# Self-attention by query tile, with a written-out order for every engine, in a two-block transformer kernel

## Chip, cores, metric

One Trainium2 chip, all eight cores, one program on each. Two cores share one of the four sequences: core 2b + g computes the 256 query rows of half g of sequence b. The time of a run is that of its slowest core, in microseconds of the device. No data passes between cores; each core computes keys and values for both halves of its sequence itself.

## What is computed

Two transformer blocks in float32 on x (4, 512, 256), with a context (4, 64, 192) and 16 heads of 16. Cut to what matters:

```python
# block 0: cross-attention to the context, then an MLP
xn, yn = layernorm(x), layernorm(ctx)
q, k, v = xn @ Wq, *split(yn @ Wkv, 2)
x = x + softmax(q k^T / 4) v @ Wproj + bproj
x = x + gelu(layernorm(x) @ W1 + b1) @ W2 + b2
# block 1: self-attention, cross-attention, gated MLP; every weight w goes through
#   delta = (max(w) - min(w)) / 255; wq = clip(round(w / delta) + zp, 0, 255); w = (wq - zp) * delta
h = layernorm(x);  x = softmax((h q1)(h k1)^T / 4) (h v1) @ o1 + x
h = layernorm(x);  x = softmax((h q2)(ctx k2)^T / 4) (ctx v2) @ o2 + x
a, b = split(layernorm(x) @ ff1, 2);  x = (a * gelu(b)) @ ff2 + x
```

## The kernel before

**Stages.** A core holds its sequence in two halves, b = 0 (its own 256 rows) and b = 1 (the other 256, needed for the keys and values of self-attention). For both it does the first cross-attention ("xa") and the first MLP (mlp0, down0), then keys and values; for its own half alone come self-attention ("sa"), the second cross-attention ("xb") and the gated MLP (mlp1, down1). A half has T = 2 query tiles of 128 rows. Beside this the weights of block 1 are quantized: their extremes (stats:n, VectorE, L1737 and L1738; ext and spread, TensorE; scal, GpSimd and VectorE), then integers in two steps (level:n on ScalarE, L1455; int:n on GpSimd, L1006), and q1 and k1 spread wide (wide, ScalarE).

**Tasks and their order.** The program is a list of tasks, each a few instructions on one engine. A name says stage, place and indices: `max:sa:g:qd:t` is the maximum for key half g, head quad qd, query tile t. Here the tasks of b = 1 bear a prime ('). `graph` states each task's duration and what it depends on; `order` runs a plan over the four compute engines and takes at every step the most urgent task (the longest way to the end, plus the numbers of the table `FAVOR`). Each engine then executes its tasks strictly in that order and waits by semaphores. The same plan gives out the eight PSUM banks. Where the plan has a gap on TensorE, `order` puts in "warm" transposes of the identity into a free bank (L1072), which keep TensorE active; each is two records in the trace.

**Loads.** x, vec, the biases and most weights go on SP's queue in the order of `FIRST`; the context, "kv" (Wkv, 512 KB) and "q" (Wq, 256 KB) go on ScalarE's queue (L1345, L1348). ck:xa and cv:xa are the context's keys and values (k and v columns of "kv"), q:xa:0 the queries of b = 0.

**Layer norms.** Of a norm n (a1, a3, b1, b2, b3), ln takes the moments, lz makes the normalized rows, lt transposes them and applies scale and shift, lh rounds to the high part and ll makes the low part (float32 products are split into two or three float32r ones); lb adds the bias of the next projection to x. A stage's two feature halves are drained by ScalarE and VectorE, one each, except for those in `BY_ACT`, which ScalarE does alone.

**Self-attention.** q and k lie in stacks of 64 rows per head (high and low parts and the maximum), so a product of 64-row weights in two row halves of the array gives two heads' scores exactly. First max (L1167, drained by VectorE with a maximum, L1629) for both key halves, all quads, both tiles: 16 of 1024 scores a row. neg:sa:qd then combines the maxima of quad qd over key halves and query tiles, transposes them and puts them into q_stack (nstack). After it, for each quad and key tile kt, exp:sa (L1208, four products of 256 query columns, ScalarE's exponential L1478 of 1024 a row) and val:sa (L1246, four column-tiled products of 32 columns, 256 wide, two records each). A quad's sum over four key tiles lies in one bank, which pv:sa:qd copies out. Then out1 (transpose to rows, division by the sums), out2 (transpose back), out3 (projection and residual), per query tile:

```python
for qd in range(4):                                  # neg:sa:qd, all of g, t
    for kt in range(KT): exp:sa:qd:kt, val:sa:qd:kt  # 256 queries, one key tile
    pv:sa:qd
for t in range(T): out1, out2, out3:sa:t             # after the last pv
```

## Time and profile before

| what | value |
|---|---|
| time, median of 3 runs | 163.26 us (163.26 to 163.55) |
| time of the profiled execution | 162.91 us |
| its span, slowest core (6) | 161.1 us (cores: 157.9 to 161.1) |
| PE busy, matmul / weight loads | 149.2 us (93%) / 123.9 us |
| DVE, ACT, POOL busy | 117.4 (73%), 99.6 (62%), 69.9 us (43%) |
| fillers (L1072) within PE | 26.8 us, 182 records |
| chain that ended last | PE 58%, DVE 18%, POOL 9%, DMA 6% |

The span runs from the first to the last instruction of the slowest core; the run's own time is 1.8 us longer. PE is TensorE, DVE VectorE, ACT ScalarE, POOL GpSimd, SP SyncE. A float32 matrix product is two records, a float32r one or a transpose is one (a filler counts two). PE's busy share includes the fillers, so 93% doesn't say that it works all the time; the stages have to be looked at one by one.

### The profile page before, as it was taken

To read this page: it belongs to the slowest core of one execution; us is meant where nothing else is said; L and a number is where in the kernel's file an instruction comes from. 1 tells how busy PE (TensorE), PEld (TensorE's weight loads), DVE (VectorE), ACT (ScalarE), POOL (GpSimd) and SP (SyncE) were. 2 spreads that over 40 slices of the span, in tenths; PEclk is the share of its full clock that TensorE was granted. 3 is DMA by queue.
4 is the path that set the end of the run, shared out by engine and by line. 5 is a ranking of instruction groups with operands and counts; after the bars stand their busy time and mean duration, and the time that the engine had idled before them with its cause. 6 is when DMAs were issued, how large, how long until landed. Compare 5 with 4: busy or idle time off the path is not lost.

```text
span 161.1 us, 3608 instructions; the slowest of 8 cores (157.9 to 161.1 us)
## 1 busy us (share of the span) xinstructions
PE 149.2 (93%) x1308; PEld 123.9 (77%) x1308; DVE 117.4 (73%) x262; ACT 99.6 (62%) x185; POOL 69.9 (43%) x132
## 2 busy tenths in 40 slices
PE   6859999999999998999989798999999999999992
PEld 6747755665899898999978685656589888899991
DVE  6743599989998999877999998882036650583862
ACT  2230127658556749999997167699825998524850
POOL 7302000899558889987354000000066995033000
PEclk9985799999999999999999999999999999999999
DMA  4899999940000000000000000000000000000001
GB/s 129 150 347 327 301 294 296 356 207 10 0 0 4 2 0 4 0 0 0 0 4 2 0 4 0 0 0 4 4 0 0 2 4 0 4 0 0 0 6 65
DMA packets 3025, 10.18 MB, mean 63 GB/s; under 512 B 448, under 2 KB 1344, under 8 KB 2368
## 3 DMA queue, kind: packets, MB, share of 16 engines
q1 hardware_dynamic: 2560, 9.07, 17.6%
q10 hardware_dynamic: 448, 0.88, 2.5%
q8 instruction: 11, 0.18, 0.5%
q14 instruction: 6, 0.05, 0.1%
HBM read 9.69 MB, written 0.26 MB: 62 GB/s over the span
## 4 chain that ended last, share of the span: by engine, by line
PE 58%; DVE 18%; POOL 9%; DMA 6%; issue 4%; ACT 2%; ACTq 1%; DVEq 0%; POOLq 0%
PE banks L1062 20%; PE banks L1072 8%; DMA w<-in_w_dram 6%; DVE negmax_of L1629 5%; PE banks L1246 5%; PE banks L1312 4%; PE banks L1208 4%; POOL hid_lo L999 4%; PE banks L1180 3%; PE banks L1233 3%; PE banks L1336 2%; DVE ext L1737 2%; DVE ext L1738 2%; POOL xs L985 2%; PE banks L1167 2%
## 5 line engine op out<-in xcount | busy, mean ns | idle before, releaser
L1072 PE MATMUL banks<-ident 128*128 128x128 f32 x182 | 26.8, 290 | 1.6 <-POOL ident L943 1.6
L1072 PEld LDWEIGHTS banks<-ident 128*128 128x128 f32 x182 | 23.8, 201 | 4.0 <-issue 1.6
L1629 DVE TENSOR_REDUCE negmax_of<-banks 128x4 f32<-128x1024 f32 x16 | 19.0, 1219 | 0.8 <-PE banks L1167 0.4
L1478 ACT ACTIVATE probs<-banks 128x1024 f32<-128x1024 f32 x16 | 15.4, 1034 | 3.0 <-PE banks L1208 3.0
L993 POOL TENSOR_TENSOR w_lo<-w,w_hi 128x512 fp32r<-128x512 f32 x8 | 10.0, 1277 | 14.8 <-ACT w_hi L1365 14.8
L985 POOL TENSOR_TENSOR xs<-xs,rows 128x256 f32<-128x256 f32 x16 | 11.4, 735 | 8.0 <-DVE lo_b L1603 5.4
L1024 POOL TENSOR_TENSOR qs<-extremes 128x8 f32<-128x8 f32 (+1 forms) x2 | 0.4, 200 | 30.5 <-DVE extremes L1755 30.5
L1738 DVE TENSOR_REDUCE ext<-raw 128x1 f32<-128x512 f32 (+1 forms) x20 | 13.5, 675 | 0.0
L1737 DVE TENSOR_REDUCE ext<-raw 128x1 f32<-128x512 f32 (+1 forms) x20 | 13.4, 670 | 0.0
L999 POOL TENSOR_TENSOR hid_lo<-hid,hid_hi 128x256 fp32r<-128x256 f32 x16 | 11.6, 753 | 0.0
L1494 ACT ACTIVATE hid<-banks,vec 128x256 f32<-128x256 f32 x16 | 7.5, 471 | 4.0 <-PE banks L1062 4.0
L1312 PE MATMUL banks<-w_hi,hid_hi 128*128 128x256 f32 x32 | 9.3, 290 | 0.5 <-POOL hid_lo L999 0.5
L1006 POOL TENSOR_SCALAR ints<-lev_kv,qs 128x512 fp32r<-128x512 int16 x12 | 9.1, 768 | 1.1 <-ACT lev_kv L1455 1.1
L1062 PE MATMUL banks<-hi_a,w_hi 128*128 128x256 f32 x32 | 9.6, 299 | 0.0
L1455 ACT ACTIVATE lev_kv<-raw,qs 128x512 int16<-128x512 f32 x12 | 8.0, 712 | 2.5 <-POOL qs L1055 2.5
L1246 PE MATMUL banks<-probs,vx 128*32 128x256 f32 x128 | 9.2, 387 | 0.0
L1062 PE MATMUL banks<-hi_a,w_lo 128*128 128x256 f32 x32 | 9.1, 283 | 0.0
L1062 PE MATMUL banks<-lo_a,w_hi 128*128 128x256 f32 x32 | 9.0, 283 | 0.0
L1312 PE MATMUL banks<-w_lo,hid_hi 128*128 128x256 f32 x32 | 9.0, 283 | 0.0
L1312 PE MATMUL banks<-w_hi,hid_lo 128*128 128x256 f32 x32 | 9.0, 282 | 0.0
L1062 PE MATMUL banks<-hi_b,wide_k 128*128 128x256 f32 x32 | 8.3, 295 | 0.5 <-DVE negmax_of L1629 0.5
L954 POOL TENSOR_SCALAR vareps<-meanvar 128x2 f32<-128x2 f32 (+1 forms) x10 | 2.1, 209 | 14.0 <-DVE meanvar L1585 13.6
(222 smaller groups left out, 434.5 us busy)
## 6 DMA issues: line engine op xcount, KB each, us to landing
raw<-in_w_dram SPq DMA_DIRECT2D x3, 1024.0 KB, 25.4
raw<-in_w_dram SPq DMA_DIRECT2D x4, 512.0 KB, 13.1
w<-in_w_dram SPq DMA_DIRECT2D x2, 1024.0 KB, 20.5
rows<-in_rows_dram SPq DMA_DIRECT2D x1, 640.0 KB, 21.5
xs<-in_x_dram SPq DMA_DIRECT2D x2, 256.0 KB, 5.2
w<-in_w_dram ACTq DMA_DIRECT2D x1, 512.0 KB, 8.7
w<-in_w_dram SPq DMA_DIRECT2D x1, 256.0 KB, 8.7
w<-in_w_dram ACTq DMA_DIRECT2D x1, 256.0 KB, 10.0
```

The costliest lines, as they stand in the source:

```text
L985: nc.gpsimd.tensor_tensor(xs[:, T * b + t, :], xs[:, T * b + t, :], rows[:, r, :], ALU.add).then_inc(S(f"biased{b}"), 1)
L993: nc.gpsimd.tensor_tensor(w_lo[:, o:o + ROUND], raw, w_hi[:, o:o + ROUND].bitcast(F32), ALU.subtract).then_inc(S("w_split"), 1)
L999: nc.gpsimd.tensor_tensor(hid0_lo[b][:, m, :], hid0[b][:, m, :], hid0_hi[b][:, m, :].bitcast(F32), ALU.subtract).then_inc(S("hid0_lo"), 1)
L1006: nc.gpsimd.tensor_scalar(ints1[:, o:o + ROUND], levels(int(rest[0])), qs[:, 4, i:i + 1], qs[:, 3, i:i + 1], ALU.min, ALU.max).then_inc(S( ...
L1062: last = nc.tensor.matmul(out_, lhs, rhs, start=(i == 0), stop=(i == len(pairs) - 1))
L1072: nc.tensor.matmul(o[:, 0:WARM_N], ident[:], ident[:, 0:WARM_N], start=True, stop=True)
L1246: mm = nc.tensor.matmul(bank(pv)[VW * j:VW * j + VW, 0:Q], vx[:, kt, h * VS:h * VS + VW], probs[:, (KT * qd + kt) % NP, j % 2 * 2 + j // 2 ...
L1312: mm = nc.tensor.matmul(o[:, t * D:t * D + D], lhs, rhs, start=(m == 0 and t == 0 and i == 0), stop=(m == M - 1 and i == 2), skip_group_ch ...
L1478: nc.scalar.activation(dst, o, ACT.Exp, scale=SCALE).then_inc(release(key), 1)
L1629: nc.vector.tensor_reduce(negmax_of[:, g, t, 4 * qd:4 * qd + 4].rearrange("p (h par) -> p par h", par=2), o.rearrange("p par (h k) -> p pa ...
L1737: nc.vector.tensor_reduce(ext[0:p_, c_max:c_max + 1], raw, AX.X, ALU.max).then_inc(S(which), 1)
L1738: nc.vector.tensor_reduce(ext[0:p_, c_min:c_min + 1], raw, AX.X, ALU.min, negate=True).then_inc(S(which), 1)
```

## The change

**Self-attention by query tile.** neg, exp, val and pv get the tile as first index. neg:sa:t:h combines the maxima of tile t for the two quads of half h. An exp unit `exp:sa:t:qd:kp` covers one query tile and two key tiles: eight products of 128 query columns instead of four of 256, with the same 1024 scores a row for ScalarE. A val unit has eight products of 128 columns (16 records) in place of four of 256 (eight). A bank holds a tile's two quads; pv:sa:t:h copies it. out1:sa:t waits for the two pv of its tile alone.

**Order.** `FAVOR` and the rule of urgency are gone; a table `SEQUENCE` holds the order of the tasks on PE, ACT, DVE and POOL word for word. Banks and fillers are still given out by `order`. There are 85 filler transposes in place of 91: 17 before the first maximum of xa as before, then 11 (21 before) up to mlp0, none in the first MLP as before, 19 (none) up to the first exp:sa, none (4) to the last val:sa, and 38 (49) up to mlp1.

**Loads.** "kv" becomes "k0" and "v0", 96 rows of 2 KB each (192 KB), on ScalarE's queue; "q" moves to SP's, third, ahead of x1. The biases ("rows") come before w1_0, w1 before w1_1, and w1_5 last.

**Split between the engines.** `BY_ACT` gains lt:b1, q:xa and out2:xa, so VectorE no longer drains half of these. Of the four stackings of the maxima ScalarE does one (two before). A chunk's maximum and minimum (stats) are separate tasks. The start of the exponential's table load and the masks of VectorE are placed in the order; the roundings level:8 to level:17, which stood behind out2:sa on ScalarE, stand ahead of it.

```diff
-FIRST = ("x0", "ctx", "vec", "kv", "q", "x1", "proj", "w1_2", "w1_0", "w1_5", "w1_3", "w2", "w1_1", "rows", "w1",
-         "w1_6", "w1_4")
+FIRST = ("x0", "ctx", "vec", "k0", "q", "v0", "x1", "proj", "w1_2", "rows", "w1_0", "w2", "w1_3", "w1", "w1_1",
+         "w1_6", "w1_4", "w1_5")
-BY_ACT = ["out2:sa"]
+BY_ACT = ["lt:b1", "q:xa", "out2:xa", "out2:sa"]
-BY_ACT_QUEUE = ("ctx", "kv", "q")
+BY_ACT_QUEUE = ("ctx", "k0", "v0")
...
-FAVOR = {
...
+SEQUENCE = {
+    PE: """
+        ctx:xb ctx:xa lt:a1:0 ck:xa q:xa:0 cv:xa max:xa:1:0 max:xa:1:1 max:xa:0:1 max:xa:0:0 lt:a1:0' kq:xa:0:0:0
...
+        exp:sa:1:3:0 val:sa:1:1:1 val:sa:1:2:0 exp:sa:1:3:1 out1:sa:0 val:sa:1:2:1 val:sa:1:3:0 val:sa:1:3:1 out2:sa:0
...
                 elif name == "exp" and rest[0] == "sa":
-                    qd, kt = int(rest[1]), int(rest[2])
-                    drained(pe, (f"neg:sa:{qd}", 0))
-                    o = claim(pe, key)
-                    for h2 in range(2):
-                        for par in range(2):
-                            r, hp = 64 * par, 2 * qd + h2
-                            mm = nc.tensor.matmul(o[:, par, h2 * Q:h2 * Q + Q],
-                                                  k_stack[r:r + ST, hp, kt * 128:kt * 128 + 128],
-                                                  q_stack[r:r + ST, hp, :], start=True, stop=True, tile_position=(r, 0))
+                    t, qd, kp = (int(n) for n in rest[1:])
+                    drained(pe, (f"neg:sa:{t}:{qd // 2}", 0))
+                    o = claim(pe, key)
+                    for k2 in range(2):
+                        for h2 in range(2):
+                            for par in range(2):
+                                r, hp, a, kt = 64 * par, 2 * qd + h2, (2 * k2 + h2) * 128, 2 * kp + k2
+                                mm = nc.tensor.matmul(o[:, par, a:a + 128], k_stack[r:r + ST, hp, kt * 128:kt * 128 + 128],
+                                                      q_stack[r:r + ST, hp, t * 128:t * 128 + 128], start=True, stop=True,
+                                                      tile_position=(r, 0))
...
+                    u, a = 8 * t + 2 * qd + kp, qd % 2 * 128
+                    for k2 in range(2):
+                        kt = 2 * kp + k2
+                        for j in range(4):
+                            h = 4 * qd + j
+                            mm = nc.tensor.matmul(bank(pv)[VW * j:VW * j + VW, a:a + 128], vx[:, kt, h * VS:h * VS + VW],
+                                                  probs[:, u % NP, j % 2, 2 * k2 + j // 2, :], start=(kt == 0),
+                                                  stop=(kt == KT - 1), tile_position=(0, VW * j))
...
-            for what in ("kv", "q"):
+            for what in ("k0", "v0"):
                 o, n = OFF0[what], W0[what][0] * W0[what][1]
-                act.dma_start(w0[:, o:o + n], w0_in[:, o:o + n]).then_inc(S(f"{what}_loaded"), 16)
+                act.dma_start(w0[0:CK, o:o + n], w0_in[0:CK, o:o + n]).then_inc(S(f"{what}_loaded"), 16)
```

**What it moves, 1: VectorE from the first keys and queries to the first combination of maxima** (k_stack and q_stack: the second step of their evacuation; L1629, now L1642: the maxima; L1649 and L1651, now L1663 and L1665: the combination, neg). Before:

```order
L1616 SCALAR_TENSOR_TENSOR k_stack<-banks,units,k_stack 128x2x256 x2
L1590 TENSOR_SCALAR rowz_b_64<-xs,meanvar_113,rstd_117 128x256 x2
L1616 SCALAR_TENSOR_TENSOR q_stack<-banks,coefs,q_stack 128x512 x2
L1596 TENSOR_SCALAR full_b_65<-banks,vec 128x256
L1629 TENSOR_REDUCE negmax_of<-banks 128x2x2 x2
L1609 CAST hi_b_66<-full_b_65 128x256
L1603 TENSOR_TENSOR lo_b_67<-full_b_65,hi_b_66 128x256 x2
L1629 TENSOR_REDUCE negmax_of<-banks 128x2x2 x2
L1616 SCALAR_TENSOR_TENSOR q_stack<-banks,coefs,q_stack 128x512 x2
L1616 SCALAR_TENSOR_TENSOR k_stack<-banks,units,k_stack 128x2x256 x3
L1629 TENSOR_REDUCE negmax_of<-banks 128x2x2 x3
L1649 TENSOR_TENSOR negmax_sa_94<-negmax_of 128x2x4
```

and now, from the third evacuation of q on:

```order
L1629 SCALAR_TENSOR_TENSOR q_stack<-banks,coefs,q_stack 128x512 x3
L1629 SCALAR_TENSOR_TENSOR k_stack<-banks,units,k_stack 128x2x256
L1642 TENSOR_REDUCE negmax_of<-banks 128x2x2
L1629 SCALAR_TENSOR_TENSOR k_stack<-banks,units,k_stack 128x2x256
L1642 TENSOR_REDUCE negmax_of<-banks 128x2x2
L1580 TENSOR_TENSOR kcb_xb<-banks,mask 128x256 x2
L1616 TENSOR_TENSOR lo_b_67<-full_b_65,hi_b_66 128x256 x2
L1629 SCALAR_TENSOR_TENSOR k_stack<-banks,units,k_stack 128x2x256
L1642 TENSOR_REDUCE negmax_of<-banks 128x2x2 x4
L1629 SCALAR_TENSOR_TENSOR k_stack<-banks,units,k_stack 128x2x256 x2
L1642 TENSOR_REDUCE negmax_of<-banks 128x2x2 x3
L1663 TENSOR_TENSOR negmax_sa_94<-negmax_of 128x8
```

Nine maxima stand ahead of the first combination in place of seven, and the drain of lt:b1' (full_b_65) and its rounding (hi_b_66) are no longer VectorE's; the context's keys for xb (kcb_xb), which stood behind it, now stand ahead of it.

**2: TensorE from the last exp units to the norm after self-attention** (o_sa: out1; o_rows_sa: out2; ints_59 with o_t_sa: out3; rowz_b_164: lt:b2; ident alone: fillers). Before:

```order
L1208 MATMUL banks<-q_stack,k_stack 128x256 x4
L1246 MATMUL banks<-probs,vx 32x256 x20
L1113 MATMUL banks<-ident,prods 128x24
L1246 MATMUL banks<-probs,vx 32x256 x4
L1072 MATMUL banks<-ident 128x128 x3
L1271 MATMUL banks<-ident,o_sa 128x128 x8
L1072 MATMUL banks<-ident 128x128 x2
L1280 MATMUL banks<-ident,o_rows_sa 128x128 x2
L1072 MATMUL banks<-ident 128x128
L1280 MATMUL banks<-ident,o_rows_sa 128x128 x2
L1062 MATMUL banks<-ints_59,o_t_sa 128x256 x4
L1072 MATMUL banks<-ident 128x128 x9
```

and now:

```order
L1213 MATMUL banks<-q_stack,k_stack 128x128 x8
L1278 MATMUL banks<-ident,o_sa 128x128 x4
L1253 MATMUL banks<-probs,vx 32x128 x24
L1287 MATMUL banks<-ident,o_rows_sa 128x128 x2
L1077 MATMUL banks<-ident 128x128
L1278 MATMUL banks<-ident,o_sa 128x128 x4
L1067 MATMUL banks<-ints_59,o_t_sa 128x256 x2
L1287 MATMUL banks<-ident,o_rows_sa 128x128 x2
L1077 MATMUL banks<-ident 128x128 x3
L1067 MATMUL banks<-ints_59,o_t_sa 128x256 x2
L1077 MATMUL banks<-ident 128x128 x3
L1126 MATMUL banks<-ident,rowz_b_164 128x128 x2
```

Tile 0's out1 has moved ahead of the last three value units, and its out2 and out3 alternate with tile 1's; fifteen fillers stood between the last value product and the norm's transposes, seven do now.

## Rows read from the trace of the kernel before

**Rows 1.** The list of cores: each core, its span, its mean clock.

```profile
core 3: 157.9 us, clock 1.000
...
core 6: 161.1 us, clock 0.979
```

**Rows 2.** Windows, core 6: length, busy (x) PE PEld DVE ACT POOL, PEclk, DMA.

```profile
0.00:18.13 18.13, 13.85 (x63) 11.32 (x63) 9.47 (x35) 3.59 (x7) 5.73 (x19) 0.81 0.86 242
18.13:46.03 27.90, 26.59 (x242) 19.39 (x241) 25.82 (x55) 15.86 (x31) 13.58 (x14) 1.00 0.58 192
46.03:73.09 27.06, 26.29 (x212) 25.59 (x211) 24.06 (x49) 20.70 (x44) 24.00 (x48) 1.00 0.01 2
73.09:95.30 22.21, 20.59 (x167) 18.02 (x166) 21.25 (x34) 16.35 (x25) 7.92 (x10) 1.00 0.01 2
95.30:117.10 21.80, 21.25 (x248) 12.73 (x247) 13.36 (x26) 17.98 (x22) 0.13 (x1) 1.00 0.01 2
117.10:146.16 29.06, 28.84 (x296) 25.32 (x293) 15.95 (x47) 18.11 (x41) 17.12 (x39) 1.00 0.01 1
```

**Rows 3.** The last of these windows, fillers (L1072) alone: PE, PEld.

```profile
117.10:146.16 29.06, 13.32 (x98) 12.25 (x98) 1.00 0.01 1
```

**Rows 4.** The chain of waits of core 6: start us, us, what.

```profile
2.60 10.00 DMA w<-in_w_dram
...
12.74 5.46 PE banks L1062 x12
```

**Rows 5.** The loads of x by SP's queue (L919).

```profile
L919 SPq DMA_DIRECT2D xs<-in_x_dram x2: 427/432/437, 0.7 to 1.7; - x2
...
DMA to landing us min/median/max: 3.2/5.2/7.3
```

**Rows 6.** A window of core 6 in the opening, columns as in rows 2.

```profile
12.00:14.00 2.00, 1.64 (x5) 1.30 (x5) 1.27 (x4) 0.00 (x0) 0.19 (x1) 0.50 1.07 399
```

**Rows 7.** The chain of waits of core 3.

```profile
12.09 2.83 PE banks L1062 x12
```

**Rows 8.** Groups by line and form: busy us, mean ns; DVE, ACT, PE.

```profile
L1629 DVE TENSOR_REDUCE negmax_of<-banks 128x4 f32<-128x1024 f32 x16 | 19.0, 1219 | 0.8 <-PE banks L1167 0.4
...
L1616 DVE SCALAR_TENSOR_TENSOR k_stack<-banks,units,k_stack 128x512 fp32r<-128x512 f32 x8 | 5.7, 743 | 0.0
...
L1737 DVE TENSOR_REDUCE ext<-raw 128x1 f32<-128x512 f32 x18 | 12.1, 670 | 0.0
...
L1621 DVE COPY qx_xa<-banks 128x256 f32<-128x256 f32 x2 | 0.8, 420 | 2.8 <-PE banks L1062 2.8
...
L1455 ACT ACTIVATE lev_kv<-raw,qs 128x512 int16<-128x512 f32 x12 | 8.0, 712 | 2.5 <-POOL qs L1055 2.5
...
L1062 PE MATMUL banks<-w,o_t_xa 128*128 128x256 f32 x16 | 4.3, 390 | 0.3 <-issue 0.3
```

**Rows 9.** The chain of waits of core 6, further on.

```profile
27.98 0.59 PE banks L1261 x16
...
111.47 0.67 PE banks L1208 x8
112.14 0.57 PE banks L1246 x8
112.70 0.43 PE banks L1208 x4
...
122.19 2.01 PE banks L1072 x18
...
135.73 1.22 PE banks L1261 x64
```

**Rows 10.** The timeline of ACT in the softmax part.

```profile
104.52 11.26 ACT L1478 ACTIVATE probs<-banks 128x1024 f32<-128x1024 f32 x12 [0.27 <-PE banks L1208]
```

**Rows 11.** The timeline of PE in xb: start us, us, what.

```profile
132.36 0.44 PE L1233 MATMUL banks<-qx_xb,kcb_xb 64*128 64x128 f32 x4
...
132.70 0.44 PE L1233 MATMUL banks<-qx_xb,kcb_xb 64*128 64x128 f32 x4
```

More of the change, by code:

```diff
@@ L369, in mlp0 @@
         return [add(DVE_, f"acc0:{t}", b, dve_us(D), [(PE, f"down0:{M - 1}", b), (POOL_, "lb:a3:0", b)],
-                    free=[("acc0", b)]) for t in range(T)]
+                    free=[("acc0", b)], behind=[(DVE_, f"acc0:{t - 1}", b)] if t else []) for t in range(T)]
     def keys(b, low):
@@ L383, in self_attention @@
     def self_attention():
-        maxima = [f"max:sa:{g_}:{qd}:{t}" for g_ in range(G) for qd in range(4) for t in range(T)]
+        maxima = [f"max:sa:{g_}:{qd}:{t}" for g_ in range(G) for t in range(T) for qd in range(4)]
         for i, st in enumerate(maxima):
@@ L414, in mlp1 @@
+        return outputs("sa", 0, [[(ACT_, f"pv:sa:{t}:{h}", 0) for h in range(2)] for t in range(T)])
     def mlp1(low):
@@ L450, in graph @@
     return g.tasks
-def small(k):
-    name, *rest = k[1].split(":")
-    n = int(rest[0]) if rest and rest[0].isdigit() else 0
-    return (n < QSMALL if name in ("stats", "level", "int") else n == 0 if name in ("ext", "spread", "scal") else True)
-def of_first(k):
-    return k[1].startswith("max:sa:0") or k[2] == 0 and stage(k[1]) in (
-        "ln:b1", "lz:b1", "lt:b1", "lh:b1", "ll:b1", "q:sa", "k:sa")
-def urgency(tasks):
-    after = {k: [] for k in tasks}
-    for k, t in tasks.items():
-        for d in t[2] + t[5]:
-            after[d].append(k)
-    far = {}
-    for k in reversed(topological(tasks)):
-        us, lat = tasks[k][:2]
-        far[k] = us + max((far[a] + (0.0 if k[0] == a[0] in IN_ORDER else lat) for a in after[k]), default=lat)
-    return far
-def topological(tasks):
-    done, out = set(), []
-    def visit(k):
-        if k not in done:
-            done.add(k)
-            for d in tasks[k][2] + tasks[k][5]:
-                visit(d)
-            out.append(k)
-    for k in tasks:
-        visit(k)
-    return out
 IN_ORDER = (PE,)
@@ L505 @@
 HALF_ROWS = ("max", "exp", "kq", "val:x")
-WINDOW = 0.16
-BEHIND, LATE, LATEST = 5.1, 81.4, 153.4
-FAVOR = {
-    "acc0": -26, "acc1": 2, "ck:xa": 91, "ck:xb": -17, "ctx:xa": 23, "ctx:xb": 46, "ctxa": -59, "ctxz": 20,
-    "cv:xa": 1, "cv:xb": -7, "down0": -1, "down1": -10, "exp:xa": -5, "ext": 43, "first": -1, "hhi": 10, "hlo": -68,
[3 rows of a table removed]
-    "lz:b2": -4, "max:xa": -9, "max:xb": 84, "neg:sa": 4, "neg:xa": -15, "neg:xb": -10, "nlow:xa": 18, "nlow:xb": -96,
-    "nstack:sa": -5, "out1:sa": -54, "out1:xa": 57, "out1:xb": -28, "out2:sa": -57, "out2:xa": -2, "out3:sa": 8,
-    "out3:xb": -10, "pv:sa": -11, "q:sa": -18, "q:xa": -3, "q:xb": 56, "scal": 1, "set:neg": 13, "set:vx": -16,
-    "spread": -4, "stats": -24, "table:exp": -3, "table:gelu": -5, "v:sa": -31, "val:sa": -47, "val:xb": -29,
-    "whi": 41, "wide:k1": -11, "wide:q1": -15, "wlo": -3}
@@ L545, in order @@
     bank_at, where, finish, out = [0.0] * 8, {}, {}, []
-    left = dict(tasks)
     def banks(claim, now):
@@ L598, in order @@
             us += now - start
-        ready.remove(k)
-        del left[k]
         if eng == PE:
@@ L632, in order @@
                 bank_at[where[c]] = max(finish[f_] for f_ in freeing[c])
-        for a in after[k]:
-            missing[a] -= 1
-            if not missing[a]:
-                ready.add(a)
     out.sort(key=lambda s_: s_[0])
@@ L1099, in _ @@
                     wait_weights(pe, w)
-                    product(o[:, 0:D], [(ctx_t[inst][:, kt, :], weight(w, kt, a, D, CK)) for kt in range(2)]).then_inc(
+                    product(o[:, 0:D], [(ctx_t[inst][:, kt, :], weight(w, kt, 0, D, CK)) for kt in range(2)]).then_inc(
                         done(key), 1)
@@ L1235, in _ @@
                 elif name == "val" and rest[0] == "sa":
-                    qd, kt = int(rest[1]), int(rest[2])
-                    pv = (f"pv:sa:{qd}", 0)
-                    last = kt == KT - 1
-                    if kt == 0:
+                    t, qd, kp = (int(n) for n in rest[1:])
+                    pv = (f"pv:sa:{t}:{qd // 2}", 0)
+                    if kp == 0 and qd % 2 == 0:
                         claim(pe, pv)
@@ L1456, in _ @@
                 elif name == "nstack":
-                    qd = int(rest[1])
-                    key = (f"neg:sa:{qd}", 0)
+                    t, h = int(rest[1]), int(rest[2])
+                    key = (f"neg:sa:{t}:{h}", 0)
                     o = filled(act, key)
```

333 lines of the change are left out of this document (201 added, 132 removed), and 3 rows, old and new, of the table FAVOR.

## The prediction

> **What bounds the kernel now.** The list of cores comes first: the time is that of the slowest core, number 6, at 161.1 us, while core 3 does the same work in 157.9 [rows 1]. The windows of core 6 [rows 2], cut where the program's stages begin, say who is full in each. In the opening (to 18.13) the granted clock of TensorE averages 0.81 and nobody is full. In the first cross-attention (to 46.03) VectorE is busy 25.82 of 27.90 us. In the first MLP (to 73.09) TensorE is busy 26.29 of 27.06 us. Up to self-attention's first exponential (to 95.30) VectorE is busy 21.25 of 22.21 us; in the softmax part (to 117.10) TensorE 21.25 of 21.80. From there to 146.16 TensorE counts as 28.84 us busy, but 98 of its records, 13.32 us, are filler transposes of the identity (L1072) that stand for waiting [rows 3]. So four stages are bound by an engine, and two, the opening and the stretch after self-attention, by latency. The rest, mlp1 and down1, is full and not touched.
>
> **The opening.** The chain of waits begins with a load of w0, issued at 2.60 and landed at 12.60, and goes from there into q:xa:0 and cv:xa, 5.46 us of TensorE [rows 4]. That load is "q", second on ScalarE's queue behind "kv", of which ck:xa needs half. On SP's queue x1 is third: issued at 1.7 it takes 7.3 us [rows 5], so it lands at 9.0. TensorE has idled before these products and then runs at clock 0.50, the 1.2 GHz level [rows 6]. On core 3, whose mean clock is 1.000 [rows 1], the same twelve records take 2.83 us, not 5.46 [rows 7]: the clock cost core 6 2.6 us. After the change q is third on SP's queue, in x1's place, and k0 alone (192 KB on 96 rows) is what ck:xa waits for. I take q landed and the other inputs of q:xa:0 ready at 10.8 in place of 12.74: 1.9 us gained. ScalarE's half of lt:a1:0 is then the last of them, an estimate: its first table load, which ran early, now waits with ctx:xa for the context. Bounds 0.6 and 2.9; the latter if all is ready soon after 9.0. With less idling before the products the clock should mostly stay up; of the 2.6 us I count 1.8 (bounds 0 and 2.6). **Opening: -3.7.**
>
> **First cross-attention.** VectorE loses q:xa and out2:xa to ScalarE: in this stage one copy of each, 0.42 us apiece (L1621 is the row; out2:xa's has its shape [rows 8]). Ahead of lt:a3 stand 18 halves of the weight statistics as before, but one (L1737, 0.67) now comes before the first maximum; scal:0:0, some 0.2 us, comes in. 0.84 + 0.67 - 0.2 = 1.3. ScalarE is busy 15.86 of 27.90 us [rows 2], so the copies cost nothing there; without that room they would cost their 0.4 us each again. The other bound is the loads' new order: if a statistic waits for its weights, in front of a maximum, the gain is gone. **-1.3** (0 to -2).
>
> **First MLP.** Eight of the sixteen records of out3:xa (4.3 us for sixteen [rows 8], so 2.1) are those of the second key half; they stood between the groups of mlp0 and now stand ahead of it, where TensorE waits for the split of lo_a. Part of them overlapped; I take **-1.5** (0 to -2.1). What it leans on is GpSimd, busy 24.00 of 27.06 us [rows 2], which makes the low halves: where one is late, TensorE waits and the gain goes.
>
> **Up to the first exponential.** This is the price of going by query tile: neg:sa:0:0 wants the maxima of two quads over both key halves, and VectorE now has nine maxima ahead of it instead of seven (1.22 each, L1629) and ten evacuations of q and k instead of nine (0.74, L1616) [rows 8]: 3.2 us. Less two instructions of lt:b1' that ScalarE takes, of the width of the 0.42 us copies: 2.4. ScalarE also gets eight roundings more (level:n, L1455, 0.71 each [rows 8]) between its own evacuations: 16.35 [rows 2] + 5.7 = 22 of some 24.6 us. **+2.4** (bounds +1.5, and +4.5 if its queue holds the evacuations back).
>
> **The softmax part.** A unit is four products of 256 columns (exp) and eight records of value products. Two exp units in a row take 0.67 us, one behind a value unit 0.43, a value unit 0.57 [rows 9]. ScalarE did its last twelve exponentials in 11.26 us without a pause, 0.94 each [rows 10]: it set the pace, TensorE was just under. Now exp has eight products of 128 columns. The nearest rows are the second cross-attention's, with 64-row weights and 128 columns: a group of four records and one of two in 0.34 us, from 132.36 to 132.70 [rows 11]. That is 0.057 a record, 0.46 for eight, and 0.1 for coming from a value unit (0.43 against 0.33): 0.55. Value records double in number and halve in width: sixteen took 0.59 us at 256 columns, 64 took 1.22 at 128 [rows 9], 0.305 for sixteen; so a unit stays at 0.57. Before, sixteen units of 0.38 + 0.57 left 6.6 of the 21.8 us for other things; k:sa:3', ext:1 and four fillers, some 2.7 together by the chain's prices (0.22 a filler [rows 9]), now come before the part. So TensorE has 16 x (0.55 + 0.57) + 3.9 = 21.8 us. So TensorE replaces ScalarE as the bound and the part keeps its length: **0** (-2 to +1.9, see the rivals). Inside it a wait appears after the fourth exp unit: neg:sa:0:1 stands behind four more maxima and two evacuations on VectorE, 6.4 us after neg:sa:0:0, and four units last some 4.5; the fillers and maxima beside it are in the 3.9.
>
> **After self-attention.** Tile 0's out1 goes ahead of the last value products, its out2, out3 and norm run beside tile 1's, and the second cross-attention is interleaved in the same way. The fillers fall from 49 transposes to 38. Nine take 2.01 us [rows 9], so 11 give 2.4, and out1:sa:0, some 0.4, has left the stretch. **-2.8** (0 to -4: a filler tells of a planned wait only, and a real one can remain).
>
> **Sum.** -3.7 - 1.3 - 1.5 + 2.4 + 0 - 2.8 = -6.9. An order fixed on four engines gives none a choice when one term is late; for stalls of that kind I put back 0.9. The profiled execution took 162.91 us (its span is 161.1), so 156.9. It is 0.35 us under the median of the runs, 163.26; I leave 156.9 as it is.
>
> **Rivals.** (a) *The clock falls again on one core*, or q lands late: the opening gives 1.9 or less, and 158.7 to 160 come out. For it: core 6 fell, and ScalarE's table load now stands directly ahead of ctx:xa. Against: there is less to wait for. (b) *Weight loads set TensorE's pace*, not columns. By the exp rows at 256 columns a product costs 0.67 / 8 = 0.084, eight cost 0.67: 16 x 0.12 = +1.9, so 158.8. Against it speaks the 0.057 of rows 11. The Trainium skill (TensorE: Matmul & The Clock Gate, section LDWEIGHTS (loading the stationary operand)) has a load last its columns over 1.2 in ns, whatever its rows. Eight loads of 128 columns in series would be an estimated 0.85 us and the sum 161.7; rows 11 show them faster, two row halves at a time. (c) *Cost goes by the record*, in both kinds: exp as in (b), a value unit 16 x 0.071 = 1.14, another +9.1: 167.9, slower than before. The change loses from a value unit of 0.8 on. For it: the records double. Against: the two kinds of value product in rows 9. (d) *Nothing stalls* and the opening gives all, 2.9 + 2.6, with no 0.9: 154.2.
>
> **Chances.** Forecast 0.50 (its own range 155.4 to 158.4), (a) 0.20, (b) 0.10, (d) 0.12, (c) 0.08. The range 154.0 to 161.0 leaves out (c) and the ends of the others. About 0.2%, 0.33 us, is what a measurement can tell from no change. Faster 0.89; same 0.03, a tail of (a) and (b); slower 0.08, which is (c).
>
> **What would show it.** Clock 1.00 on every core and the first maximum of xa at 13.5 to 14.5; q landed before 11; mlp0 begun at 41 and k:sa at 66.5; 24 to 25 us from there to the first exp; an exp unit of 0.50 to 0.60 and a value unit of 0.57; 26 us from the last value product to mlp1. I am wrong if the softmax part exceeds 24 us, or if the stretch after it keeps its 29 us with fewer fillers.

## The result, and the profile after

The changed kernel takes **164.49 us** (median of 20 runs), the kernel before 162.96 us in 20 runs beside it: a ratio of 1.0077, 95% interval 1.0045 to 1.011. The change makes the kernel slower by about 0.8%. I had forecast 156.9 with a range of 154.0 to 161.0. (In some executions one die is slower at a lower granted clock; the ratios and the counts of cores below leave these out, and with them the profiles of e5_levels and e6_fill.) The profiled execution took 162.92 us and is one of the three fastest of the 20, so its stages show the change at its better end. Its cores (span, mean granted clock):

```profile
core 0: 158.3 us, clock 1.000
core 1: 160.4 us, clock 0.989
...
core 5: 160.7 us, clock 1.000
core 6: 160.7 us, clock 1.000
```

The windows of core 0, cut as in [rows 2]: first maximum of xa, mlp0, first key product, first exp:sa, end of val:sa, mlp1, end of down1.

```profile
13.86:40.67 26.81, 26.66 (x229) 18.46 (x229) 24.02 (x54) 16.29 (x32) 14.38 (x20) 1.00 0.74 248
40.67:67.59 26.92, 25.30 (x203) 24.37 (x203) 22.58 (x48) 22.67 (x50) 22.91 (x43) 1.00 0.00 2
67.59:94.02 26.43, 26.43 (x216) 23.67 (x214) 24.74 (x38) 21.01 (x33) 14.89 (x29) 1.00 0.01 2
94.02:115.27 21.25, 21.00 (x421) 17.39 (x420) 10.64 (x21) 17.04 (x20) 0.00 (x0) 1.00 0.01 3
115.27:141.43 26.16, 25.77 (x271) 22.26 (x267) 15.02 (x44) 11.05 (x30) 8.20 (x15) 1.00 0.01 1
141.43:155.07 13.64, 11.97 (x99) 11.59 (x97) 6.49 (x16) 7.64 (x18) 5.07 (x7) 1.00 0.01 1
```

Stage lengths, from the starts of these groups on TensorE. Behind the first cross-attention the eight cores of a profile agree within 0.4 us; of that stage the least is given (its mean over the cores is 28.1 before, 27.0 after, and 27.3, 27.1 and 26.7 in the last three), of the opening the mean over the cores. The last three columns are kernels of the next section.

| stage, us | before | forecast | after | e9_three | e10_order | e12_all |
|---|---|---|---|---|---|---|
| opening | 16.1, 16.6 (two profiles) | -3.7 | 14.75 | 13.5 | 13.6 | 13.9 |
| first cross-attention | 27.9 | -1.3 | 26.7 | 26.8 | 26.7 | 26.1 |
| first MLP | 27.0 | -1.5 | 26.9 | 26.9 | 26.5 | 25.7 |
| to the first exponential | 22.2 | +2.4 | 26.4 | 26.4 | 21.9 | 21.0 |
| softmax part | 21.8 | 0 | 21.25 | 21.25 | 24.0 | 22.4 |
| after self-attention | 29.05 | -2.8 | 26.15 | 26.15 | 26.15 | 26.45 |
| mlp1 to down1 | 7.75 | 0 | **9.6** | 7.75 | 7.75 | 7.75 |

The chain of waits of core 6, whose first number is the start in us, names most of the losses:

```profile
6.46 3.41 PE banks L1077 x16
10.41 1.28 ACT L1378
...
47.64 2.89 POOL hid_lo L1004 x4
51.57 0.92 POOL qs L1050
...
144.22 1.05 POOLq L817
145.27 2.27 POOL ints L1011 x3
```

Eight slow fillers and ScalarE's table load lie on it in the opening (before, a load of w0 [rows 4]); in the first MLP it runs through GpSimd; and at the end it runs through three integer steps, in the stretch that I had called "full and not touched". **That stretch** on core 0, ScalarE, then GpSimd:

```profile
145.21 1.02 ACT L1516 ACTIVATE hid<-banks,vec,qs 128x256 f32<-128x256 f32 x2 [2.97 <-POOL ints L1011]
```

```profile
136.65 0.19 POOL L959 TENSOR_SCALAR vareps<-meanvar 128x1 f32<-128x1 f32 x1 [8.93 <-DVE meanvar L1598]
...
141.44 1.42 POOL L990 TENSOR_TENSOR xs<-xs,rows 128x256 f32<-128x256 f32 x2 [2.50 <-DVE lo_b L1616]
142.86 2.26 POOL L1011 TENSOR_SCALAR ints<-lev_kv,qs 128x512 fp32r<-128x512 int16 x3
```

ScalarE stands 2.97 us before its first activation of mlp1. The hidden layer is written where the roundings lie, so it waits for all integer steps. The new order puts int:17 to int:19 behind lb:b3, which waits for the last low part of b3; ahead of it GpSimd has 8.93 us of nothing to do.

**VectorE and a load.** In the new order the statistic stats:1:0 stands ahead of nlow:xa:0, which TensorE's exp products need. Core 5, then core 0:

```profile
20.93 0.69 DVE L1751 TENSOR_REDUCE ext<-raw 128x1 f32<-128x512 f32 x1 [2.91 <-DMA raw<-in_w_dram]
```

```profile
18.92 0.69 DVE L1751 TENSOR_REDUCE ext<-raw 128x1 f32<-128x512 f32 x1 [1.12 <-DMA raw<-in_w_dram]
```

The load w1_0 lands when the wait ends. On core 5 the first cross-attention takes 29.3 us instead of 26.7. This core begins first of all, at 13.38, and ends among the last. The two cores with the latest openings, 16.0 and 16.3 us, don't wait and take 26.7.

**Up to the first exponential.** VectorE's groups on core 0 from the first key product to the transposes of the first combination:

```profile
L1642 DVE TENSOR_REDUCE negmax_of<-banks 128x4 f32<-128x1024 f32 x9 | 10.8, 1218 | 0.8 <-PE banks L1172 0.7
...
L1603 DVE TENSOR_SCALAR rowz_b<-xs,meanvar,rstd 128x256 f32<-128x256 f32 x2 | 1.0, 548 | 0.0
...
L1580 DVE TENSOR_TENSOR kcb_xb<-banks,mask 128x256 f32<-128x256 f32 x2 | 0.7, 414 | 0.0
```

From the first addition of acc0' to the end of the combination VectorE takes 23.4 us (67.86 to 91.24), before 19.2 (73.36 to 92.56). The difference of 4.2 is the whole growth of the stage, 22.2 to 26.4.

**The clock.** On core 1 q:xa:0 (eight records) takes 3.62 us instead of 1.95. The window of that core, with the granted clock of 0.50 in the third column from the end (the 1.2 GHz level):

```profile
12.00:14.00 2.00, 2.00 (x7) 1.55 (x6) 1.43 (x6) 0.00 (x0) 0.89 (x2) 0.50 1.06 281
```

In the profiles that are counted, every core whose q:xa:0 took over 3 us has a mean granted clock of 0.990 or less, and one other core has. So the clocks of the runs tell how often this happens: 202 of 600 cores are below 0.992 in the kernel before (its runs beside the experiments), 27 of 144 in the changed kernel. In 13 of 18 runs of the changed kernel such a core is the slowest.

**Outside the span.** In every run of the changed kernel the time is 2.1 to 2.2 us longer than the span of its slowest core; before it is 1.7 to 1.9. These 0.4 us are in all kernels with the new order, they are in no stage of the table, and no run shows what they are.

### The profile page after: what moved, and what is told of

It is laid out like the page before. It is cut to its first block, busy times and chain, and to the rows that moved or that the text cites. A ratio compares the mean times of both kernels' runs of the same rounds, so it can differ in the third digit from the quotient of the medians.

```text
span 160.7 us, 3963 instructions; the slowest of 8 cores (158.3 to 160.7 us)
## 1 busy us (share of the span) xinstructions
PE 149.9 (93%) x1488; PEld 129.1 (80%) x1488; DVE 113.0 (70%) x255; ACT 98.8 (62%) x185; POOL 71.2 (44%) x132
## 4 chain that ended last, share of the span: by engine, by line
PE 63%; POOL 14%; DVE 9%; ACT 5%; issue 3%; DMA 3%; POOLq 1%; ACTq 0%; DVEq 0%
PE banks L1067 18%; PE banks L1077 8%; PE banks L1213 5%; PE banks L1253 5%; PE banks L1238 4%; PE banks L1185 4%; POOL hid_lo L1004 4%; PE banks L1172 3%; DMA ctx_rows<-in_ctx_dram 3%; PE banks L1343 3%; POOL ints L1011 2%; PE banks L1319 2%; POOL xs L990 2%; PE banks L1268 2%; PE banks L1278 2%
## 5 line engine op out<-in xcount | busy, mean ns | idle before, releaser
L1077 PE MATMUL banks<-ident 128*128 128x128 f32 x170 | 27.6, 308 | 1.6 <-POOL ident L948 1.6
L1077 PEld LDWEIGHTS banks<-ident 128*128 128x128 f32 x170 | 24.5, 218 | 3.4 <-POOL ident L948 1.6
L1642 DVE TENSOR_REDUCE negmax_of<-banks 128x4 f32<-128x1024 f32 x16 | 19.2, 1218 | 2.7 <-PE banks L1172 2.5
L1753 DVE TENSOR_REDUCE ext<-raw 128x1 f32<-128x512 f32 (+1 forms) x20 | 13.0, 673 | 0.0
L1751 DVE TENSOR_REDUCE ext<-raw 128x1 f32<-128x512 f32 (+1 forms) x20 | 12.9, 671 | 0.0
L1213 PEld LDWEIGHTS banks<-q_stack,k_stack 64*128 64x128 f32 x128 | 8.2, 187 | 2.3 <-issue 2.1
L1213 PE MATMUL banks<-q_stack,k_stack 64*128 64x128 f32 x128 | 9.7, 278 | 0.2 <-ACT probs L1486 0.2
L1416 ACT ACTIVATE k_stack<-banks,units 128x512 fp32r<-128x512 f32 x8 | 6.2, 778 | 4.6 <-PE banks L1067 4.5
L1253 PE MATMUL banks<-probs,vx 128*32 128x128 f32 x256 | 8.9, 276 | 0.0
```

The source lines that it names most:

```text
L1077: nc.tensor.matmul(o[:, 0:WARM_N], ident[:], ident[:, 0:WARM_N], start=True, stop=True)
L1213: mm = nc.tensor.matmul(o[:, par, a:a + 128], k_stack[r:r + ST, hp, kt * 128:kt * 128 + 128], q_stack[r:r + ST, hp, t * 128:t * 128 + 128] ...
L1253: mm = nc.tensor.matmul(bank(pv)[VW * j:VW * j + VW, a:a + 128], vx[:, kt, h * VS:h * VS + VW], probs[:, u % NP, j % 2, 2 * k2 + j // 2, : ...
L1642: nc.vector.tensor_reduce(negmax_of[:, g, t, 4 * qd:4 * qd + 4].rearrange("p (h par) -> p par h", par=2), o.rearrange("p par (h k) -> p pa ...
L1751: nc.vector.tensor_reduce(ext[0:p_, c_max:c_max + 1], raw, AX.X, ALU.max).then_inc(S(which), 1)
L1753: nc.vector.tensor_reduce(ext[0:p_, c_min:c_min + 1], raw, AX.X, ALU.min, negate=True).then_inc(S(which), 1)
```

## The experiments

Ratios are to the kernel before, run on the same chip in the same session; the changed kernel itself has 1.0077. The edits are to the changed kernel.

**e1_ints**, GpSimd's order:

```diff
-        ... lb:b2:1 int:15 int:16 ln:b3:0 ln:b3:1 lb:b3:0 lb:b3:1 int:17 int:18 int:19 lb:b1:0'
+        ... lb:b2:1 int:15 int:16 int:17 int:18 int:19 ln:b3:0 ln:b3:1 lb:b3:0 lb:b3:1 lb:b1:0'
```

> Edit to the changed kernel: on GpSimd the integer steps int:17 to int:19 go ahead of ln:b3:0 instead of behind lb:b3:1; nothing else. Theory (integers late): ScalarE's first activation of mlp1 waits for all integers, since the hidden layer lies where their inputs were, and the three steps stand behind a bias addition that starts only when b3 is done. Then the stretch from the first mlp1 product to the first down1 product falls from 9.6 us on every core to 7.7 to 7.8, as in the kernel before, all stages ahead stay within 0.1 us, and the time falls by 1.9. Rival (order of the groups): the new order of mlp1 and hid (1 2 3 5 0 6 4 7) holds back down1:0; then ScalarE's first activation comes 2.5 us earlier but the stretch stays at 9 us or more, and the time falls by less than 0.6.

Measured: 7.75 us from mlp1 to down1 on all eight cores, the stages from the first MLP on otherwise unchanged; ratio 0.9959 (0.9912 to 1.0006), which is 0.0118 or 1.9 us below the changed kernel's. The first activation of mlp1 waits 0.41 us, for its product:

```profile
142.81 0.56 ACT L1516 ACTIVATE hid<-banks,vec,qs 128x256 f32<-128x256 f32 x1 [0.41 <-PE banks L1067]
```

The theory holds. The new order of mlp1's groups costs nothing.

**e2_rows** and **e3_stats**, two ways to take VectorE's wait for w1_0 away:

```diff
-FIRST = (..., "proj", "w1_2", "rows", "w1_0", "w2",
+FIRST = (..., "proj", "w1_2", "w1_0", "rows", "w2",
```

```diff
-        ... lt:a1:0' stats:1:0 stats:5:1 nlow:xa:0 stats:0:0
+        ... lt:a1:0' nlow:xa:0 stats:5:1 stats:1:0 stats:0:0
```

> Edit to the changed kernel: in the order of the loads the biases (rows, 640 KB) go behind w1_0 instead of ahead of it, so w1_0 should land some 1.9 us earlier (at 16 to 19 us instead of 17.7 to 20.9). Theory (statistic waits for its load): VectorE stands at the statistic stats:1:0 of w1_0 with nlow:xa:0 behind it, which TensorE's exp products need. Then the stretch from the first maximum of xa to the first mlp0 product falls from 26.7 to about 25.9 us on most cores and no core shows the 29.3 of core 5; the time falls by 0.8 or more. Rival (the stretch is bound elsewhere): it stays at 26.7, because after the wait VectorE, which has the same work, is the bound anyway; a core with a long stretch would still appear.

> Edit to the changed kernel: on VectorE nlow:xa:0 goes ahead of the statistics stats:1:0 and stats:5:1 instead of behind them; loads as in the changed kernel. Theory (statistic waits for its load): TensorE's group q:xa:0' to exp:xa:0:1:0 shortens from 2.0 us to about 1.2 on most cores. But the wait for w1_0 does not vanish, it is moved: stats:1:0 then stands ahead of the second half's maxima. I expect 26.0 us for the stretch from the first maximum to mlp0 on cores where w1_0 lands by 19, and 26.7 to 28 where it lands later. Rival (bound by VectorE's work): 26.7 everywhere, nothing gained.

Measured: e2_rows 1.0079 (1.0027 to 1.0131), e3_stats 1.0132 (1.0053 to 1.021). With w1_0 earlier (it lands at 13.8 to 17.2 us), seven cores have 26.7 to 26.8 us and the eighth 27.6; there is no long stage in this profile, but the 26.7 stay, and so does the time. So of the theory the wait on the outlier is right, the 25.9 is not. One profile does not show that long stages are gone: e1_ints has none over 27.7 without this edit, and e9_three has one with it. e3_stats refuted theory and rival: 27.4 to 27.5 on seven cores, 28.3 on one. nlow's own input is ready only later; moved ahead, it leaves VectorE idle 1.62 us where the statistics had filled the time:

```profile
18.90 0.48 DVE L1691 SCALAR_TENSOR_TENSOR neg_t_xa<-banks,lower,neg_t_xa 128x256 fp32r<-128x256 f32 x1 [1.62 <-ACT neg_t_xa L1435]
```

**e4_table**, ScalarE's order:

```diff
-        ctx:xa lt:a1:0 q:xa:0 cv:xa table:start lt:a1:0' ...
+        table:start ctx:xa lt:a1:0 q:xa:0 cv:xa lt:a1:0' ...
```

> Edit to the changed kernel: ScalarE's table load stands first in its order again, as in the kernel before. Theory (the load of the table lies on the opening's chain, between ctx:xa and ck:xa): ctx_t_xa is ready 1.3 us earlier; the first maximum of xa starts 0.6 to 0.9 us earlier on cores whose k0 landed by 9, and 0 to 0.5 earlier on the others, whose ck:xa waits for k0. Mean of the opening 14.75 to about 14.2. Rival (fillers and x decide): the fillers before ctx:xa and the products of lt:a1:0 end where they ended, and the opening keeps its 13.4 to 16.3 us; second rival (clock): TensorE idles differently, and its slow stretches move, so that the mean changes by more than 1 us either way.

Measured: ratio 0.9968 (0.9938 to 0.9997), mean opening 14.4. Three cores begin at 13.0 to 13.3, with ck:xa at 9.1 to 9.7 us, but two of them then take 28.7 and 30.6 us for the first cross-attention, waiting 1.76 and 3.11 us for w1_0. The time fell by more than the 0.5 us that I expected of the mean opening, from a ratio of 1.0077 to 0.9968; fewer falls of the clock would fit it (8 of 80 cores below 0.992), but no run isolates them. In the changed kernel the load stands between ctx:xa's product and ctx_t_xa (core 0):

```profile
8.01 1.28 ACT L1378 ACT_TABLE_LOAD   x1 [8.01 <-PE banks L1087]
9.30 0.80 ACT L1378 ACTIVATE ctx_t_xa<-banks,vec 96x128 f32<-96x128 f32 x2
```

The Trainium skill (ScalarE: Activation LUTs, section What ACT_TABLE_LOAD costs) puts 1.28 us on the load and some 1.4 us more on a drain. The trace has the load's 1.28 us and no drain: ScalarE had nothing running before it, and ctx_t_xa begins at 9.30, where the load ends.

**e5_levels**: the roundings level:8 to level:17 back behind out2:sa, where the kernel before has them, their integer steps likewise.

```diff
-        ... level:7 level:8 v:sa cv:xb level:9 level:10 level:11 k:sa:1' k:sa:0' level:12 ... exp:sa:0:0:1 level:17
+        ... level:7 v:sa cv:xb k:sa:1' k:sa:0' ... exp:sa:0:0:1
...
-        ... out2:sa:1 lt:b2:0 level:18 q:xb:0
+        ... out2:sa:1 level:8 level:9 level:10 lt:b2:0 level:11 level:12 q:xb:0
```

> Edit to the changed kernel: the roundings level:8 to level:17 of ScalarE go back behind out2:sa, in the places that they have in the kernel before, with their integer steps on GpSimd likewise (so int:17 to int:19 stand ahead of ln:b3 too, as in e1_ints: 1.8 us of the stretch from mlp1 to down1 goes with them). The question is what made the stretch from the first key product to the first exponential 4.2 us longer than before. Theory (VectorE's queue: nine maxima, ten evacuations and ck:xb ahead of the first combination): it stays between 25.7 and 26.4 us, since VectorE idles less than 1 us in it. Rival (ScalarE's queue: the eight more roundings hold the evacuations back): it falls to 24.5 or less. In the stretch after self-attention ScalarE gets ten roundings, 7 us: 26.2 becomes 26.5 to 28.

Measured: 25.85 us up to the first exponential, 27.75 after self-attention, mlp1 to down1 7.75. Nine roundings fewer ahead of the first exponential (3 in place of 12 from the first key product on; the kernel before has 5) take off 0.6 us of the +4.2, so the rival fell; that VectorE's queue is the rest is tested by e10_order. Put back, the roundings cost 1.6 of the 2.9 us that the stretch after self-attention gained. Ratio 0.9964 (0.9915 to 1.0013), with the 1.8 us of e1_ints in it.

**e6_fill**, four fillers instead of eight ahead of ctx:xa.

```diff
+            if k[1] == "ctx:xa":
+                n = min(n, 4)
```

> Edit to the changed kernel: four fillers ahead of ctx:xa in place of eight; all else as it is. On the cores whose context lands after 5.5 us these fillers take 226 ns a record instead of 122 (3.6 us instead of 1.95), and ctx:xa stands behind them. Theory (late fillers make the slow openings): ctx:xa starts no later than 8.5 us on every core, the slowest opening falls from 16.3 to 18.7 (four profiles) to below 15.5 where no product q:xa:0 takes 3.4 us, and the mean from 15.2 to 14.5 or less. Rival (the slow rate is only moved): with fewer fillers the products behind them (lt:a1:0, ck:xa, q:xa:0) run at the slow rate instead, and the mean stays at 14.8 or more.

Measured: ratio 1.0054 (1.001 to 1.0098), no gain that shows. On the cores with a late context ctx:xb to ck:xa takes 5.1 us; in the profiles with eight fillers it takes 6.8 where all of them are slow. Locally the theory holds. The 15.95 us of mean opening tell little, since three contexts of this profile land after 6.5 us, one near 8. But q:xa:0 took over 3 us on four of its eight cores, and in the runs 22 of 72 cores have a clock below 0.992, where the changed kernel has 27 of 144. That points to the rival, by which the slow rate only moves to the products behind; it is no proof.

**e7_lz**, on GpSimd and VectorE:

```diff
-        ... hlo:0' hlo:2' hlo:1' ln:b1:0 hlo:3'
+        ... hlo:0' hlo:2' ln:b1:0 hlo:1' hlo:3'
...
-        ... ln:b1:1 stats:13:1 stats:19:1 stats:17:0 lz:b1:0
+        ... ln:b1:1 stats:13:1 lz:b1:0 stats:19:1 stats:17:0
```

> Edit to the changed kernel: on GpSimd ln:b1:0 goes ahead of hlo:1' instead of behind it, on VectorE lz:b1:0 ahead of two of the three statistics that stood before it. The question is why the first MLP took 26.9 us where I forecast 25.5. Theory (in-order waits): TensorE's wait of 1.0 us at lt:b1:0 for lz:b1:0 goes, and the stretch from mlp0 to the first key product falls from 26.9 to 26.0 or 26.2. Rival (GpSimd's hlo steps set the pace, 22.9 of 26.9 us busy and always one behind): hlo:1' and all behind it come 1 us later, the wait returns at down0:3' or down0:4', and the stretch stays at 26.6 to 26.9.

Measured: the first MLP 27.3 us on seven of eight cores, 0.4 longer; ratio 1.0046 (1.0004 to 1.0089). GpSimd stood 0.90 us at ln:b1:0 for VectorE's moments, time in which it had made hlo:1', and all its later low parts came later. The rival is nearer than the theory, though its 26.6 to 26.9 was missed too: a wait put into GpSimd's sequence lengthens the stage. e12_all, with that sequence reordered as a whole and the other engines' too, has 25.7 us, 1.3 less than before. Which of its moves did it was not taken apart, so that GpSimd's sequence sets the pace is likely and not shown.

**e8_before**, the kernel before once more:

> The kernel before, unchanged, for the opening of eight more cores. Theory (the forecast leaned on one profile, whose slowest core was an outlier): the opening (to the first maximum of xa) varies from core to core as in the other profile, 14.9 to 18.1 with mean 16.1; in four profiles with the changed opening the mean is 15.2 and the slowest 16.3 to 18.7, so the gain of the slowest core is small. I expect mean 16 to 16.5 and slowest 17.5 to 19. All stages behind it within 0.1 us of the first profile. Rival (the changed opening really is no better): mean 15.2 to 15.6 here.

Measured: openings 14.8 to 18.4, mean 16.6, all stages behind the first cross-attention as in the first profile. q:xa:0 took over 3 us in 4 of 8 cores, in both profiles together in 7 of 16. In six profiles with the changed opening (after, e1, e2, e3, e7, e11) it did in 8 of 48, with mean openings of 14.75 to 15.7 us and slowest cores of 16.0 to 18.7; with the table load first (e4, e9, e10, e12) in 2 of 32, mean 13.5 to 14.4, slowest 14.2 to 16.1.

**e9_three**: e1_ints, e2_rows and e4_table together.

> The changed kernel with three edits together: the integer steps ahead of ln:b3 (e1_ints), ScalarE's table load first (e4_table), rows behind w1_0 (e2_rows). If they add: mlp1 to down1 7.75 us (-1.8), opening on cores with an early k0 13.0 to 13.3, mean 14.4 to 14.9, and no first cross-attention over 28 us (e4_table had 28.7 and 30.6, waiting for w1_0). Time 161.5 to 162.3, ratio to the kernel before 0.990 to 0.997. Rival (the slow openings decide, whatever the order): ratio 0.997 or more.

Measured: 160.38 us, ratio **0.9834** (0.9791 to 0.9878), better than expected. The gains add, and the openings are closer together (12.8 to 14.2). But one first cross-attention is over 28 us, against the expectation: 28.7 on core 1. VectorE stands there for the load w1_3, whose statistics stand ahead of three maxima of the second half:

```profile
25.21 1.28 DVE L1751 TENSOR_REDUCE ext<-raw 128x1 f32<-128x512 f32 x2 [2.70 <-DMA raw<-in_w_dram]
```

So with w1_0 earlier, single cores wait for the next load instead.

**e10_order**: e9_three, a new order between the first key and the last value product, and in `graph` each maximum no longer depends on the one three before it (a rule of the plan; the program never waited for it). VectorE's order:

```diff
-        ... max:sa:0:3:0 max:sa:0:1:1 max:sa:0:2:1 max:sa:0:1:0 k:sa:1' k:sa:0' max:sa:0:0:1 max:sa:1:1:0 max:sa:1:0:0 neg:sa:0:0
+        ... k:sa:1 k:sa:0' k:sa:1' max:sa:0:1:0 max:sa:1:0:0 max:sa:1:1:0 k:sa:2' neg:sa:0:0 k:sa:3' ck:xb max:sa:1:2:0
```

> As e9_three, and the order between the first key product and the last value product is searched anew, with the rule dropped that each maximum waits for the one three before it: six maxima in place of nine and no ck:xb stand ahead of neg:sa:0:0 on VectorE, and half of the roundings of ScalarE stand behind the first exponential. Theory (VectorE's queue set the first exponential): by its rows 3 x 1.2 + 0.7 = 4.3 us less ahead of the combination, so the first exponential comes 3.4 to 4.3 us earlier (26.4 becomes 22.1 to 23.0). Three maxima more then lie beside the softmax part: 21.3 to 22 us. Together -3.2 to -4, time 158 to 159. Rival (TensorE or ScalarE is next): the first exponential comes less than 2.5 us earlier; second rival (VectorE is late inside the softmax part): that part grows to 23 or more and takes the gain back.

Measured: 157.69 us, ratio **0.9688** (0.9635 to 0.9741). The first exponential comes 4.6 us earlier after the first key product, with six maxima in place of nine and no ck:xb ahead of the combination. The order of the other engines changed with it, and fewer roundings stand ahead, which alone were worth up to 0.6 us (e5_levels); the other 4.0 are what VectorE's rows ask for, 4.3. So VectorE's queue was the main cause. The softmax part grew by 2.8 us to 24.0, as the second rival has it, but for another reason: TensorE is full there (it idles 0.3 us in the part). Its timeline, e10_order first and the changed kernel below:

```profile
107.59 0.66 PE L1215 MATMUL banks<-q_stack,k_stack 64*128 64x128 f32 x8
108.19 0.65 PE L1255 MATMUL banks<-probs,vx 128*32 128x128 f32 x16
108.76 0.66 PE L1215 MATMUL banks<-q_stack,k_stack 64*128 64x128 f32 x8
```

```profile
107.38 1.11 PE L1213 MATMUL banks<-q_stack,k_stack 64*128 64x128 f32 x16
108.42 1.08 PE L1253 MATMUL banks<-probs,vx 128*32 128x128 f32 x32
109.43 1.11 PE L1213 MATMUL banks<-q_stack,k_stack 64*128 64x128 f32 x16
```

Start to start, an exp and a value unit in turn take 1.17 us, two and two 2.05, that is 1.03 a pair: every change of kind costs 0.1 to 0.15. e10_order has 32 changes between 64-row, 32-column and full weights in the part, the changed kernel 24. That and three more maxima (0.34 to 0.43 each) give 1.8 to 2.5 of the 2.8.

**e11_late**, with e1_ints in it, TensorE's order:

```diff
-        ... exp:sa:1:3:1 out1:sa:0 val:sa:1:2:1 val:sa:1:3:0 val:sa:1:3:1 out2:sa:0 out1:sa:1 out3:sa:0
+        ... exp:sa:1:3:1 val:sa:1:2:1 val:sa:1:3:0 val:sa:1:3:1 out1:sa:0 out1:sa:1 out2:sa:0 out3:sa:0
```

> The changed kernel with the edit of e1_ints, and TensorE's out1:sa:0 and out2:sa:0 moved back behind the last value product and behind out1:sa:1, as in the kernel before. The question is what shortened the stretch after self-attention by 2.9 us; putting the roundings back (e5_levels) cost 1.6 of them. Theory (tile 0's early output is the other half): the stretch grows from 26.2 to 26.9 to 27.5. Rival (TensorE waits for tile 1 in any case, tile 0 has slack): it stays at 26.2 to 26.4, and the other 1.3 lie in the interleaving of the second cross-attention. All other stages as in e1_ints.

Measured: 27.65 us after self-attention, 1.5 more; more than expected. Tile 0's early output is worth 1.5 us, the roundings 1.6 (e5_levels); singly taken out they come to 3.1, near the 2.9; both together were not taken out. Ratio 0.9997 (0.9932 to 1.0062), the 1.8 us of e1_ints included.

**e12_all**: e10_order's edits with all stages reordered, and the change of kind priced in the plan; a piece of TensorE's order, from e10_order:

```diff
-        ... exp:sa:1:2:0 val:sa:1:1:0 exp:sa:1:2:1 val:sa:1:1:1 exp:sa:1:3:0 val:sa:1:2:0 exp:sa:1:3:1
+        ... exp:sa:1:2:0 val:sa:1:0:1 val:sa:1:1:0 exp:sa:1:2:1 exp:sa:1:3:0 exp:sa:1:3:1
```

> As e10_order, with the order searched anew in all stages, with a price of 0.1 us where TensorE goes from exp to value products and back (64-row, 32-column and full weights), which e10_order showed: its units alternate one by one, 1.17 us a pair, where the changed kernel has them two by two at 1.06. Table load first, rows behind w1_0. Theory (the switches are what made the softmax part 24.0 us there): it comes back to 22.2 to 23.0 with the first exponential still 21 to 22.5 us after the first key product; the first MLP falls from 26.5 to 25.5 to 26.2, with GpSimd's steps reordered. Time 155.5 to 157, ratio 0.953 to 0.963. Rival (VectorE's and ScalarE's work in that part): it stays at 23.6 or more though the switches are fewer.

Measured: **154.37 us**, ratio **0.9463** (0.9418 to 0.9508), better than the range that I gave. The softmax part has 23 changes of kind and eight maxima and takes 22.4 us, 1.1 more than the changed kernel's, which is what three more maxima cost. All cores end within 2.4 us of each other:

```profile
core 1: 152.4 us, clock 0.998
...
core 5: 150.0 us, clock 1.000
```

## Why the prediction was wrong

**Opening, -3.7: mis-sized.** It was read off core 6 of one profile, the slowest of eight. The mean opening fell by 1.2 us (16.3 in two profiles, 15.1 in six), that of the slowest core by 0.8 (18.3 to 17.5 on average). q landed before 11, as I had it. But q's load was the last thing only because it hid the rest: eight fillers that take 3.6 us on some cores and 1.95 on others, and the table load between ctx:xa and ck:xa. I had named the table load and put no price on it beyond the 10.8 us; with it in its old place the mean is 0.7 us lower (e4_table), and 1.6 lower with w1_0 earlier too (e9_three). The clock fell on fewer cores, 8 of 48 against 7 of 16 by the profiles, 27 of 144 against 202 of 600 by the runs, but one of eight is enough for the time. Rival (a), "the clock falls again on one core", came true, at a chance of 0.20; its 158.7 to 160 lacked what follows.

**First cross-attention, -1.3: right** on most cores (-1.2). The bound that I had set, "if a statistic waits for its weights, in front of a maximum, the gain is gone", came true on core 5, with twice the size: 2.91 us of waiting for w1_0. A long stage was there before, too (29.5 us on core 1 of the first profile, where GpSimd stood 1.43 us for the biases).

**First MLP, -1.5: wrong, -0.1.** The out3 products left, and TensorE is busy 25.30 us of the stage instead of 26.29 [rows 2], but it idles 1.6 us instead of 0.8. The longest of these waits is for the normalized rows of b1:

```profile
PE banks L1126 <- DVE rowz_b L1603: 0.8, 1, 0.8
```

Behind them stands, as far as e7_lz tells, GpSimd, with the scales of the quantization (L1044 to L1060) and the low halves in one sequence almost without a gap from 38 to 58 us; this part of the cause stays open. I had said that the gain leans on GpSimd and took it all the same: I counted the work that left TensorE and not the wait that takes its place.

**Up to the first exponential, +2.4: +4.2**, within its bounds but 1.8 off. The two maxima and the evacuation are right. ck:xb (0.7 us) stood ahead of the combination on the order that I quoted, and was not in the sum. lz:b1:0' took 0.3 more, and VectorE stood some 0.8 us more between its instructions. I gave ScalarE's added roundings (seven by the trace, not eight) no price inside the +2.4; without them the stage is 0.6 us shorter (e5_levels).

**Softmax part, 0: -0.5**, and right in its mechanism: TensorE is busy 21.00 of 21.25 us and ScalarE no longer sets the pace. The wait that I saw after the fourth exp unit doesn't appear. An exp unit took 0.50 to 0.59 (forecast 0.55), a value unit 0.46 to 0.57 (0.57). Rivals (b) and (c) fell. The rule of the Trainium skill cited there (TensorE: Matmul & The Clock Gate, section LDWEIGHTS (loading the stationary operand)) gives an estimated 0.85 us for eight loads in series. The trace is faster, so they don't go in series; two row halves at a time would fit, as in rows 11.

**After self-attention, -2.8: -2.9**, right in size, in part by luck. Tile 0's early output, which I gave as the reason, is worth 1.5 us (e11_late); 1.6 come from the roundings (e5_levels), which I had counted only as load in the stage ahead.

**mlp1 to down1, "full and not touched": wrong, +1.85.** This is the step that failed most plainly: a wait put at nothing without a look. TensorE's groups there are the same, in another order that costs nothing; what moved was GpSimd's int:17 to int:19, past lb:b3, and I read the order of two engines only. e1_ints settles it.

**Sum.** 164.5 us came out where 156.9 was forecast, 7.6 more. On the slowest core, opening and first cross-attention together fell by 1.8 us (46.2 in two profiles, 44.4 in six, on average) where 5.0 was forecast: 3.2 lost. The first MLP lost 1.4, the exponential 1.8, mlp1 1.85; the softmax part gave 0.5 and the stretch behind it 0.1. That is 7.65 us, of which I had put back 0.9 for stalls; 0.4 lie outside the span. The last 0.5 us or so stay open. The slowest core is, by these profiles, not one that adds a late opening to a wait for w1_0: the cores over 28 us in the first cross-attention all open by 14.3 us, and in 13 of 18 runs the slowest core has the lowered clock of the opening.

What going by query tile is worth by itself no run shows, since the kernel before was never given an order of the new kind. But it need not cost what it cost here: from the first key product to the last value product the kernel before takes 44.1 us, the changed kernel 47.7 and e12_all 43.5. With the order mended in all stages the same computation takes 154.4 us.

## What to carry to other kernels

An order written out for in-order engines has to be read on every engine, and at each instruction asked what its wait covers in the program, not only in the plan: here the plan lacked ScalarE's wait for all integers, had loads earlier than they land on some cores, and held a rule between maxima that nobody needed. Where a term is taken from the slowest core of one profile, look at the same term on all eight first. A gain on one engine counts only if the engine that it waits for has room at that place, by its own sequence and not by its busy share.
